# Gated cross-attention and FP8-style FFN on one core: down weights in eleven pieces, and four transposes spread over the first down product

**Trace summary.** How to read it: one execution, slowest core, us unless ns; L and a number is a source line. 1 busy time by engine, 2 the same in 40 slices (tenths; PEclk the granted TensorE clock), 3 DMA queues, 4 the chain that set the end, 5 groups by cost and what they waited for, 6 DMA issues and landing times.

```text
span 584.7 us, 8012 instructions
## 1 busy us (share of the span) xinstructions
PE 576.3 (99%) x2950; PEld 311.7 (53%) x2950; DVE 479.5 (82%) x1056; ACT 176.2 (30%) x227; POOL 43.5 (7%) x73
## 2 busy tenths in 40 slices
PE   9999989999999999999999999999999999999997
PEld 8658855464544645455454644446454464544454
DVE  6998995878988789796897979977899778996862
ACT  2273344131431324223431224313153131431210
POOL 3343100100001000010000100000000100000000
PEclk9999999999999999999999999999999999999999
DMA  7999998953156322553327333263333500151112
GB/s 308 272 213 213 220 211 176 358 164 93 35 96 219 91 90 52 130 161 99 90 45 195 101 90 99 54 179 103 102 92 63 171 19 18 36 117 56 37 36 73
DMA packets 78187, 72.70 MB, mean 124 GB/s; under 512 B 65104, under 2 KB 65360, under 8 KB 77008
## 3 DMA queue, kind: packets, MB, share of 16 engines
q1 hardware_dynamic: 73824, 55.33, 33.7%
q0 software_dynamic: 4336, 17.04, 14.4%
HBM read 65.54 MB, written 8.39 MB: 126 GB/s over the span
## 4 chain that ended last, share of the span: by engine, by line
PE 89%; DMA 7%; DVE 2%; issue 1%; POOL 0%; POOLq 0%
PE ps_gate L625 21%; PE ps_up L625 21%; PE ps_down L632 12%; PE ps_misc L632 11%; PE ps_misc L511 10%; DMA w_down<-down_main 7%; PE ps_misc L543 7%; PE ps_up L600 1%; PE ps_gate L605 1%; PE ps_gate L600 1%; DVE w_down L973 1%; PE ps_down L641 1%; PE ps_misc L472 1%; PE ps_up L543 1%; PE ps_gate L543 1%
## 5 line engine op out<-in xcount | busy, mean ns | idle before, releaser
L625 PE MATMUL ps_gate<-w_gate,qT 128*128 128x512 bf16 x560 | 132.3, 379 | 0.0
L625 PE MATMUL ps_up<-w_up,qT 128*128 128x512 bf16 x560 | 132.3, 379 | 0.0
L412 ACT ACTIVATE act_sb<-ps_gate,fac 128x512 f32<-128x512 f32 x80 | 54.8, 686 | 252.2 <-DVE hmag L962 132.0
L625 PEld LDWEIGHTS ps_gate<-w_gate,qT 128*128 128x128 bf16 x560 | 54.7, 98 | 68.3 <-issue 3.8
L905 DVE SCALAR_TENSOR_TENSOR act_sb<-ps_up,fac,act_sb 128x512 f32<-128x512 f32 x80 | 59.9, 748 | 37.1 <-PE ps_up L625 32.0
L625 PEld LDWEIGHTS ps_up<-w_up,qT 128*128 128x128 bf16 x560 | 54.8, 98 | 66.2 <-issue 3.4
L632 PE MATMUL ps_down<-w_down,hq 128*128 128x512 bf16 x336 | 77.1, 379 | 2.9 <-DMA w_down<-down_main 2.9
L632 PE MATMUL ps_misc<-w_down,hq 128*128 128x512 bf16 x315 | 72.6, 379 | 0.0
L944 DVE SCALAR_TENSOR_TENSOR act_sb<-hmag,act_sb 128x512 f32<-128x512 bf16 (+1 forms) x88 | 59.3, 674 | 0.9
L331 POOL TENSOR_TENSOR rstd<-veps,nhalf 128x1 f32<-128x1 f32 x32 | 25.6, 800 | 437.9 <-DVE veps L804 437.9
L632 PEld LDWEIGHTS ps_down<-w_down,hq 128*128 128x128 bf16 x336 | 32.6, 98 | 40.6 <-issue 3.6
(11 more groups left out here) (128 smaller groups left out, 534.6 us busy)
## 6 DMA issues: line engine op xcount, KB each, us to landing
x_row<-x SPq DMA_DIRECT2D x16, 512.0 KB, 4.3
out<-x_row SPq DMA_DIRECT2D x14, 512.0 KB, 7.1
xT<-x_t SPq DMA_DIRECT2D x6, 1024.0 KB, 6.7
ctxT<-ctx_t SPq DMA_DIRECT2D x12, 512.0 KB, 4.7
ctx_sb<-ctx SPq DMA_DIRECT2D x6, 1024.0 KB, 5.0
w_gate<-gate_main POOLq DMA_DIRECT2D x10, 512.0 KB, 21.0
w_up<-up_main POOLq DMA_DIRECT2D x10, 512.0 KB, 22.9
w_down<-down_main POOLq DMA_DIRECT2D x2, 1536.0 KB, 40.1
```

Source lines behind the costliest of these rows:

```text
L412: act.activation(act_sb[:, p % 2, :], ps_gate[p % 2][:, :], ACT.Silu, scale=fac[:, 2:3]).then_inc(s_silu, 1)
L625: m = pe.matmul(bank[p % 2][:, :].rearrange("p (a n) -> p a n", a=2), qT[:, w, k, t * P:(t + 1) * P], wt[:, 2 * n:2 * n + 2, k, :], start= ...
```

**Starting point.**

- measured, median of 3: 587.42 us (586.66 to 589.09)
- profiled execution, its own time: 586.52 us
- its span in the profile: 584.7 us
- PE busy: 576.3 us (99%)
- VectorE busy: 479.5 us (82%)
- ScalarE busy: 176.2 us (30%)
- queue of the weights (software): 17.04 MB in 4336 packets
- PE clock granted: 0.999 of full

**Computes.**

```python
x = x + tanh(g_xattn[0]) * xattn(ctx, ctx, layernorm(x))        # softmax over 256 context rows
h = layernorm(x)
gate = (fp8(h / s_gi) * s_gi) @ (gate_w * s_g).T                 # 1024 -> 2752
up   = (fp8(h / s_ui) * s_ui) @ (up_w * s_u).T
hid  = silu(gate) * up
x = x + tanh(g_ffn[0]) * (fp8(hid / s_di) * s_di) @ (down_w * s_d).T   # 2752 -> 1024
```

**Patch.** The down weights come in eleven loads: ten of two steps, and the last with step 20 and the two copies of the tail. Before, there were seven, of 6, 6, 2, 2, 2, 2 and 1 steps. The bytes, the queue and the order are the same. The four transposes of row 1 stand after steps 7, 11, 15 and 18; before, two stood after step 11, one after 15 and one after 17.

```diff
-PIECES = 7
+PIECES = 11
@@
-        piece_from = (0, 6, 12, 14, 16, 18, 20)
+        piece_from = tuple(range(0, KI - 1, 2))
         piece_to = piece_from[1:] + (KI - 1,)
         last_piece = len(piece_from) - 1
@@ def down_row0():
                     for g in range(NG):
                         down_step(0, g, k, k == 0, False)
-                    if k == 11:
-                        q_transposes(1, 0)
-                        q_transposes(1, 1)
-                    if k == 15:
-                        q_transposes(1, 2)
-                    if k == 17:
-                        q_transposes(1, 3)
+                    if k in (7, 11, 15, 18):
+                        q_transposes(1, (7, 11, 15, 18).index(k))
```

**Predicted.** TensorE was taken to bound the kernel; minus 2.87 us of removed waits plus about 1.1 us of new waits at the last pieces gave a gain of 1.7 us, to 585.7 us, range 584.2 to 587.5.

**Effect.** The edit hardly moved the run time (-0.18%).

| | before | after |
|---|---|---|
| median of 20 runs | 587.32 us (586.52 to 589.09) | 586.67 us (585.39 to 587.23) |
| ratio after to before | | 0.9982 (95% interval 0.9974 to 0.9991) |
| profiled execution, its own time | 586.52 us | 587.20 us |
| its span | 584.7 us | 585.4 us |
| packets of the weights' queue | 4336 | 4912 |

What follows compares the result with a forecast made beforehand.

Steps and rivals of the forecast that it cites:

- The bound and the direction: Whole kernel bound by TensorE; in row 0's down product it gains on the loads, then meets them late.
- the new waits: TensorE's waits at row 0's last pieces: 0.7 us at step 18, 0.3 us more at step 20, about 1.1 in all.
- the pace of the large pieces: Weights' queue in row 0: two steps arrive every 2.43 us, kept for smaller pieces since they move the same bytes.
- The cap: TensorE's idle times for row 0's down weights, 0.93 us and 1.94 us, limit the gain to 2.87 us.
- what was said of them: Row 1's transposes: VectorE gets the first earlier, its third turn is ready before step 15 ends, no wait results.
- strongest way to end slower: Transpose after step 7 holds TensorE until 91.65 us, costing 4.5 us less the 1.7 gain: 590.2 us; slower given 0.06.

Runs made afterwards that it cites:

- the shortened stream: The full change with the loads of steps 10 to 20 left out, each step k using the weights of step k modulo 10: 583.69 us against 587.60, ratio 0.9929.

**Why the gain was smaller than forecast.**

**Main cause of the outcome.** The change gains because TensorE no longer waits for six steps' weights at once, and it gains little because row 0's down product ends with the stream of weights, not with TensorE's own work. With the loads of steps 10 to 20 left out and the same matmuls, the stretch from the end of the up product to row 1 took 21.44 us and the kernel 583.69 us; with every load it takes 24.63 us before, 23.77 us with the eleven pieces and the transposes left where they were, and 24.81 us in the profile of the full change, whose stream was issued 1.53 us later. Those eleven pieces alone gave the gain of the full change, ratio 0.9977 (0.9965 to 0.9989) against 0.9982. The waits at steps 0 and 6 became waits at steps 10 to 20.

Each row of the table is one profiled execution:

| profile | first weight load issued | row 1's gate product begins | between |
|---|---|---|---|
| seven loads, before | 11.18 us | 103.80 us | 92.62 us |
| seven loads, transposes spread | 11.39 us | 103.97 us | 92.58 us |
| eleven loads, waits as before | 12.61 us | 105.74 us | 93.13 us |
| twenty-one loads, waits as before | 12.68 us | 106.12 us | 93.44 us |
| eleven loads, each waited for | 11.12 us | 102.88 us | 91.76 us |
| the full change | 12.71 us | 104.59 us | 91.88 us |

**The bound and the direction were right.** The forecast read TensorE's two idle times before steps 0 and 6 as the only ones for the down weights, and said that TensorE would gain there and meet the stream at the last pieces. The down product did start without a wait, 0.88 us after the up product's last group began, and the stretch did shrink: 0.74 us from the first weight load on. In the profiled executions what is gained there is the whole gain: from row 1's first gate matmul to the end it is 480.8 to 480.9 us in the profiles of before, of the full change, of the pieces alone and of the shortened stream.

**The size was off, at the step that priced the new waits.** The forecast took the pace of the large pieces (two steps every 2.43 us) for the small ones, put the release of step 18 at 98.1 us and of step 20 at 100.6 us, and so had 1.1 us of new waits and a gain of 1.7 us, to 585.7 us. The median came out at 586.67 us, 0.65 us below before (1.06 us between the means). With eleven loads whose stream was issued within 0.06 us of before's, step 18 was released at 98.88 us and step 20 at 101.38 us, each 0.8 us later than forecast, and the new waits were 23.77 - 21.44 = 2.3 us. Row 1 then began at 102.88 us, where 102.1 us had been forecast: the same 0.8 us. The median still lies in the forecast range (584.2 to 587.5 us) because that range was wide, reaching up to no gain at all, and not because the new waits were priced right.

**What delays the release.** The last load of the down weights was complete at 101.25 us with eleven pieces and the transposes of before, and at 100.65 us before, for the same bytes, although its stream was issued 0.06 us earlier. The load that completes the first twelve steps let TensorE go on 77.22 and 77.25 us after the first weight load in two profiles with seven loads, 77.71 to 77.91 us in three with eleven, and 78.08 us in one with twenty-one. With twenty-one loads, and TensorE waiting as before, the kernel was slower than before, ratio 1.0016 (1.0005 to 1.0028); with eleven and those waits the time alone does not show a cost (0.9997, 0.9985 to 1.0010). So the change is two effects of opposite sign: waiting piece by piece is worth 1.25 us (93.13 to 91.88 us), and the smaller loads cost 0.5 to 0.7 us.

It is the last part of a load that comes late, not the first. A load counts its semaphore up in 16 increments, and the trace has the time of each. For the load that completes the twelfth step, the first increment came at 86.30 us before, at 87.03 us with seven loads and the transposes spread, and at 86.44 us with the eleven pieces and the transposes of before; the last came 2.00, 1.44 and 2.46 us after it. Before and with the eleven pieces, TensorE began the step 0.13 to 0.14 us after that last increment. What holds the last increments back stays open. So does whether it is the number of loads or the size of their packets: each further load adds 144 packets (4336 before, 4912 with eleven, 6352 with twenty-one), so these runs change both together, and the delay is not in proportion to either.

**The fixed part of a load, and where splitting pays.** The Trainium skill, "DMA: Bandwidth & Descriptors", section "Anatomy of one DMA — SWDGE (gpsimd) path" (the path that GpSimd feeds), gives a fixed part of about 2.0 us for each DMA, most of it completion. Paid one after the other, four more loads would cost about 8 us by that, an estimate from the page; the traces show 0.5 to 0.7 us, so in this queue nearly all of it overlaps. The Trainium skill, "Perfetto Trace Analysis", section "DMA Optimizations", says that splitting DMAs may let some work start sooner, and may end the whole sooner where the DMA engines are idle. The trace agrees with the first half: the down product began without its wait of 0.93 us. The condition of the second half is not met here, as the DMA engines were busy for 90% or more of every slice of the stretch, and the stream ended later; no run here splits a load while they are idle.

**The cap was a little low.** The forecast took 2.87 us, the two idle times in the list of waits, for all that could be gained. Against the run without waits, the same trace holds 3.19 us, since the listed idle time ends at a modelled end of the matmul before.

**The transposes did what was said of them, and no more.** VectorE got its first slot back early, its third turn was made before step 15 ended, and no transpose held TensorE: the one after step 7 began 0.43 us after the last pair of matmuls of step 7. The forecast's strongest way to end slower was that this transpose holds TensorE, until 91.65 us, because row 1's first turn is not ready. Timeline of VectorE, the end of the first turn, before and then after:

```profile
85.67 0.42 DVE L988 TENSOR_SCALAR qrow<-qrow 128x1024 bf16<-128x1024 bf16 x1
```

```profile
86.27 0.42 DVE L983 TENSOR_SCALAR qrow<-qrow 128x1024 bf16<-128x1024 bf16 x1
```

After, VectorE finished this turn at 86.69 us and TensorE came to it at 87.57 us, so the feared hold was 0.9 us away. The profile of before had the turn finished at 86.09 us, 1.0 us ahead of the 87.1 us at which the forecast saw the transpose: the 91.65 us was the third turn's wait, and the hold was overpriced. Spread alone, with seven loads, the transposes moved nothing: ratio 1.0004 (0.9991 to 1.0018), and both waits were still there (1.25 and 1.93 us).

**What to carry to other kernels.**

Before splitting a load to start work sooner, work out when its last piece lands: if the consumer outruns the stream, only the work left after the last piece counts, and the early waits return as late ones. A finer split has a price of its own in a loaded queue, here 0.5 to 0.7 us for four more loads, so split only where a wait is taken away. To compare profiles whose start varies, measure from the event that drives the stage (here the first issue of the stream), not from the start of the span.

**What was not expected of the hardware.**

The stream's start varies between executions: the first weight load, which waits for row 1's input, was issued at 10.94 to 11.39 us in four profiles and at 12.61 to 12.71 us in three. Since the stream ends the stage, that shift of 1.2 to 1.8 us goes on to row 1's start, and is larger than the change itself. Issuing the loads of the down weights kept GpSimd for 0.53 to 0.56 us each, whatever their size: 3.71 us for seven, 5.92 us for eleven and 11.74 us for twenty-one.

The granted clock differs between the kernels too. In those that wait for six steps' weights at once (the kernel before, seven loads with the transposes spread, and eleven or twenty-one loads with the waits of before), the mean granted clock of an execution was 0.994 to 0.997 of full in 31 of 82 executions, and 0.999 or 1.000 in the others. In the 38 executions of the full change, of the pieces alone and of the shortened stream it never fell below 0.999. Of 29 executions of before, the ten at the lower clock took 588.7 us on average and the nineteen others 587.3. The gain does not hang on it: the pieces alone, always at the higher clock, took 586.3 us on average, 1.0 us less than those nineteen. But part of the gain by time, and of the cost of twenty-one loads (7 of 12 at the lower clock, against 6 of 17 for before beside them), may be the clock's. No trace of an execution at the lower clock was kept, so where in it the clock fell, and what that cost, stays open.
